# Token rows in f32, GpSimd's weight subtractions in pieces, and the variance term on GpSimd, in an attention and mixture-of-experts block

**Profile.** The page is one execution under the profiler, slowest core; times in us unless marked ns, Lnnn a source line. Parts: engine busy times, 40 slices in busy tenths (PEclk is TensorE's granted clock), DMA queues, the critical chain, the costliest instruction groups (busy, mean ns, idle before and its releaser), DMA issues.

```text
span 476.6 us, 10524 instructions
## 1 busy us (share of the span) xinstructions
PE 386.5 (81%) x3536; PEld 347.3 (73%) x3536; DVE 286.5 (60%) x708; ACT 186.5 (39%) x341; POOL 176.2 (37%) x198
## 2 busy tenths in 40 slices
PE   0734889999788978840199999999999999999990
PEld 0524779999687978830189999989899998887770
DVE  1279796888999999868054445555554444643320
ACT  1354767666567746420033322223233233122210
POOL 6237224343377438558202222222233322231212
PEclk9955775555567557755589999999999999999997
DMA  6998940000011001215312322223222333232101
GB/s 180 331 374 297 373 150 22 12 13 11 12 59 59 11 12 69 81 59 177 98 50 53 57 47 46 46 47 48 46 47 48 56 48 45 36 48 33 23 14 22
DMA packets 31144, 38.86 MB, mean 82 GB/s; under 512 B 3435, under 2 KB 27960, under 8 KB 31096
## 3 DMA queue, kind: packets, MB, share of 16 engines
q1 hardware_dynamic: 22856, 28.38, 18.2%
q0 software_dynamic: 7248, 9.72, 12.3%
q10 hardware_dynamic: 992, 0.09, 0.1%
HBM read 25.28 MB, written 12.90 MB: 80 GB/s over the span
## 4 chain that ended last, share of the span: by engine, by line
PE 66%; DVE 17%; issue 5%; DMA 4%; POOL 4%; ACT 1%; SPq 1%; POOLq 0%; DVEq 0%; ACTq 0%
PE pS L880 23%; PE pP L899 21%; PE pO L741 7%; PE pP L732 4%; POOL token_rows L486 3%; PE pT L792 3%; DVE mx L1123 2%; DMA prob<-in_v_b 2%; DVE xn L1070 2%; DVE prob L1130 1%; PE pS L838 1%; DVE qT L1188 1%; PE pO L857 1%; PE pS L818 1%; DVE rt_c L991 1%
## 5 line engine op out<-in xcount | busy, mean ns | idle before, releaser
L549 POOL DMA_INDIRECT out<-xn,blk_tok x39 | 60.8, 1559 | 178.8 <-ACT xn L682 143.9
L880 PE MATMUL pS<-probT,W 128*128 128x256 f16 (+1 forms) x1104 | 115.9, 260 | 0.1
L899 PE MATMUL pP<-W,hidS 128*128 x936 | 105.9, 273 | 3.4 <-issue 2.9
L880 PEld LDWEIGHTS pS<-probT,W 128*128 x1104 | 98.0, 98 | 13.9 <-issue 0.6
L899 PEld LDWEIGHTS pP<-W,hidS 128*128 128x128 f16 x936 | 90.8, 98 | 15.0 <-issue 4.3
L1282 DVE CAST hidS<-prob 128x512 f16<-128x512 f32 x78 | 33.5, 429 | 104.8 <-PE pP L899 83.5
L673 ACT ACTIVATE prob<-pS 128x512 f32<-128x512 f32 x78 | 46.6, 598 | 96.6 <-PE pS L880 96.6
L510 POOL TENSOR_TENSOR W<-W 128x1024 f16<-128x1024 f32 x20 | 47.1, 2365 | 87.2 <-ACT W L648 87.1
L741 PEld LDWEIGHTS pO<-vbd,probT 128*128 128x128 f32 (+1 forms) x320 | 62.4, 293 | 1.5 <-issue 1.2
L741 PE MATMUL pO<-vbd,probT 128*128 128x51 f32 (+1 forms) x320 | 61.9, 366 | 0.6 <-ACT probT L586 0.3
L1284 DVE TENSOR_TENSOR hidS<-prob,hidS 128x512 f16<-128x512 f32 x78 | 54.0, 692 | 2.7
(11 more groups left out here) (176 smaller groups left out, 432.5 us busy)
## 6 DMA issues: line engine op xcount, KB each, us to landing
W<-in_w SPq DMA_DIRECT2D x16, 1024.0 KB, 5.9
rows<-token_rows SPq DMA_DIRECT2D x39, 132.5 KB, 2.7
X<-in_x SPq DMA_DIRECT2D x4, 512.0 KB, 10.2
out<-X SPq DMA_DIRECT2D x16, 128.0 KB, 1.7
token_rows<-W SPq DMA_DIRECT2D x8, 132.5 KB, 2.2
out<-xn,blk_tok POOLq DMA_INDIRECT x39, 4.0
token_rows<-rows,sloti POOLq DMA_INDIRECT x24, 2.8
prob<-in_wkT SPq DMA_DIRECT2D x1, 256.0 KB
```

The lines of the kernel that those rows point to most:

```text
L549: pool.indirect_dma_start(out=out[:, :], out_offset=bass.IndirectOffsetOnAxis(ap=blk_tok[:, n:n + 1], axis=0), in_=yb[:, i % 2, h, :], in_ ...
L880: mm = pe.matmul(hbank[s % NS][:, m * w:(m + 1) * w], We[:, at(e), k, ws, f * P:(f + 1) * P].rearrange("p o n -> p (o n)"), xT[:, xp, k, : ...
L899: mm = pe.matmul(ybank[i % 2][:, h * D:(h + 1) * D], hidS[:, s % NS, hp, m * w + h * P:m * w + (h + 1) * P], We[:, at(e), 2 + f // (KF // ...
```

**Starting point.**

- median of 3 runs: 474.98 us (474.62 to 475.37)
- the profiled execution's own time: 478.32 us
- its span: 476.6 us
- TensorE busy: 386.5 us, 81%
- VectorE busy: 286.5 us, 60%
- ScalarE busy: 186.5 us, 39%
- GpSimd busy: 176.2 us, 37%
- mean granted TensorE clock: 0.801 of full speed
- chain of waits by engine: TensorE 66%, VectorE 17%, issue 5%, DMA 4%, GpSimd 4%

**Computes.**

```python
x = x + tanh(g_xattn) * xattn(layernorm(x), ctx_1024)      # masked softmax attention
n = layernorm(x)
p = softmax(n @ gate_w)                                    # [tokens, 8]
w, idx = top_k(p, 2); w = w / w.sum()
h = gelu(einsum('bnd,edf->benf', n, w1))                   # 256 -> 1024
y = einsum('benf,efd->bend', h, w2)                        # 1024 -> 256
x = x + tanh(g_ffn) * (the two chosen experts' y, weighted by w)
```

**Patch.** The rows that are scattered and read back hold the 256 features in f32 and no longer as two f16 halves; their size in bytes stays. Tiles are normalised straight into an eight-tile row buffer, and the splits in the attention stage (on ScalarE and GpSimd) go, with the late buffer. In the expert stage the transposes are of f32 (2 per 128 rows for 4 of f16), ScalarE makes the high half from PSUM (`x_high`), and VectorE subtracts for the low half, where it copied both halves before. GpSimd's weight subtractions are cut into four pieces of 256 columns, and the addition of EPS to the variance moves from VectorE to GpSimd. Two of every four scatters of a group are issued at the start of the next step.

```diff
-    RW = 2 * D + 2 + 2 * E
+    RW = D + 1 + E
+    PIECE = 256
...
-        rows = sb("rows", [P, GT, RW], F16)
+        rows = sb("rows", [P, 2 * GT, RW], F32)
-        xn2 = sb("xn2", [P, GT, D], F32)
...
             def step(s, u, grp):
...
-                    pool.wait_ge(row_lo, t0 + GT)
+                    pool.wait_ge(xn2_ready, (grp + 1) * GT)
...
-                    scatter(0, *group)
-                    scatter(1, *group)
+                    scatter(0, grp)
+                    scatter(1, grp)
+                    if grp == NT // GT - 1:
+                        scatter(2, grp)
+                        scatter(3, grp)
+                if u == 0 and s >= 3 * GT:
+                    pool.wait_ge(xn2_ready, min(s - GT, NT))
+                    scatter(2, s // GT - 3)
+                    scatter(3, s // GT - 3)
...
                     for c in (1, 0) if u in POOL_LOW else (1,):
-                        pool.tensor_tensor(W[:, at(t * 2 + c), 1, :].rearrange("p o f -> p (o f)"),
-                                           Wf[:, at(t * 2 + c + 2), :].rearrange("p o f -> p (o f)"),
-                                           W[:, at(t * 2 + c), 0, :].rearrange("p o f -> p (o f)"),
-                                           ALU.subtract).then_inc(w_lo, 1)
+                        for n in range(0, F, PIECE):
+                            ins = pool.tensor_tensor(W[:, s * 2 + c, 1, n:n + PIECE], Wf[:, s * 2 + c + 2, n:n + PIECE],
+                                                     W[:, s * 2 + c, 0, n:n + PIECE], ALU.subtract)
+                        ins.then_inc(w_lo, 1)
...
-                    pool.wait_ge(ve2_done, t + 1)
+                    pool.wait_ge(mv2_done, t + 1)
...
+                    pool.tensor_scalar(ve2[:, a, :], mv2[:, a, 1:2], EPS, None, ALU.add).then_inc(ve2_done, 1)
+                    pool.wait_ge(ve2_done, t + 1)
                     pool.tensor_tensor(rstd2[:, a, :], ve2[:, a, :], neghalf[:, 0:1], ALU.pow).then_inc(rstd2_done, 1)
-                t, r = s - 7, (u + 1) % GT
-                if live(t) and not late(t):
-                    pool.wait_ge(row_hi, t + 1)
-                    pool.tensor_tensor(rows[:, r, D:2 * D], xn2[:, r, :], rows[:, r, 0:D],
-                                       ALU.subtract).then_inc(row_lo, 1)
-                if isinstance(s, int) and s == NT + 2 * UNROLL - 2:
-                    for t in range(NT - GT, NT):
-                        pool.wait_ge(row_hi, t + 1)
-                        pool.tensor_tensor(rows_late[:, t % GT, D:2 * D], xn2[:, t % GT, :], rows_late[:, t % GT, 0:D],
-                                           ALU.subtract).then_inc(row_lo, 1)
...
+            def x_high(i):
+                n = len(units[i]) * D
+                act.wait_ge(xbT_ps, i + 1)
+                if i > 1:
+                    act.wait_ge(h_ps, first_step[i - 1])
+                act.activation(xbT[:, i % 2, 0:n], tbank[i % 2][:, 0:n], ACT.Copy).then_inc(xbT_hi, 1)
+
+            x_high(0)
+            x_high(1)
             gelu(0)
             for i in range(1, NJ):
+                if i + 1 < NJ:
+                    x_high(i + 1)
                 gelu(i)
...
-                    for n in range(2 * KD):
-                        mm = pe.transpose(tbank[i % 2].bitcast(F16)[:, n * w + h * P:n * w + (h + 1) * P],
-                                          xb[:, i % 2, h, n * P:(n + 1) * P], ident16[:, :])
+                    for k in range(KD):
+                        mm = pe.transpose(tbank[i % 2][:, k * w + h * P:k * w + (h + 1) * P],
+                                          xb[:, i % 2, h, k * P:(k + 1) * P], ident[:, :])
...
-                    dve.tensor_scalar(xn2[:, r, :], X[:, at(t), :].rearrange("p o d -> p (o d)"), mv2[:, a, 0:1],
+                    dve.tensor_scalar(rows[:, r, 0:D], X[:, at(t), :].rearrange("p o d -> p (o d)"), mv2[:, a, 0:1],
                                       rstd2[:, a, :], ALU.subtract, ALU.mult).then_inc(xn2_ready, 1)
...
-                    dve.wait_ge(mv2_done, t + 1)
-                    dve.tensor_scalar(ve2[:, a, :], mv2[:, a, 1:2], EPS, None, ALU.add).then_inc(ve2_done, 1)
...
-                dve.tensor_copy(xbT[:, i % 2, 0:2 * KD * w], tbank[i % 2].bitcast(F16)[:, 0:2 * KD * w]).then_inc(xbT_sb, 1)
+                dve.wait_ge(xbT_hi, i + 1)
+                dve.tensor_tensor(xbT[:, i % 2, KD * w:2 * KD * w], tbank[i % 2][:, 0:KD * w], xbT[:, i % 2, 0:KD * w],
+                                  ALU.subtract).then_inc(xbT_sb, 1)
```

More of the change, by code:

```diff
@@ L56, in flamingo_moe_block @@
     sent = [MB // P * sum(len(units[n]) for n in range(i % 2, i + 1, 2)) * 16 for i in range(NJ)]
-    RW = 2 * D + 2 + 2 * E
-    TOK = slice(2 * D, 2 * D + 2)
-    WTS = slice(2 * D + 2, RW)
+    RW = D + 1 + E
+    TOK = slice(D, D + 1)
+    WTS = slice(D + 1, RW)
     NS = 4
@@ L65, in flamingo_moe_block @@
     POOL_LOW = (1,)
+    PIECE = 256
     WCH = 4 * E
     LG = SW
-    xs = nc.dram_tensor("token_rows", [E * CAP, RW // 2], I32).ap()
+    xs = nc.dram_tensor("token_rows", [E * CAP, RW], I32).ap()
     with ExitStack() as ctx:
@@ L131, in flamingo_moe_block @@
         named = setup_view(NU * E, "spare")[0:1, :].rearrange("p (j e) -> p j e", j=NU)
-        zrows = setup_view(RW // 2, "spare").bitcast(F16)
+        zrows = setup_view(RW, "spare")
         weighed = xn[:, :, :].rearrange("p a d -> p (a d)")[:, 0:NU * E].rearrange("p (j e) -> p j e", j=NU)
         upto = setup_view(E * E, "spare").rearrange("p (e k) -> p e k", e=E)
-        uexp, urow, srow = (probT[0:1, GT * RW // 2 + o:GT * RW // 2 + o + n]
+        uexp, urow, srow = (probT[0:1, 4 * D + o:4 * D + o + n]
                             for o, n in ((0, NU), (NU, NU), (2 * NU, E)))
@@ L141, in flamingo_moe_block @@
         xbT = probT[:, 0:4 * D].bitcast(F16).rearrange("p (a n) -> p a n", a=2)
-        rows_late = probT[:, 0:GT * RW // 2].bitcast(F16).rearrange("p (t d) -> p t d", t=GT)
-        yb = xn2[:, 0:4, :].rearrange("p (a h) d -> p a h d", a=2)
+        yb = rows[:, 4:8, 0:D].rearrange("p (a h) d -> p a h d", a=2)
         gate = sb("gate", [P, KD, E], F32)
@@ L158, in flamingo_moe_block @@
         gffn = sb("gffn", [P, 1], F32)
-        iota_i = xn2[:, :, :].rearrange("p a d -> p (a d)")[:, 0:2 * NU].bitcast(I32).rearrange("p (s j) -> p s j", s=2)
+        iota_i = rows[:, :, :].rearrange("p a d -> p (a d)")[:, 0:2 * NU].bitcast(I32).rearrange("p (s j) -> p s j", s=2)
         stat1 = xn2T[:, :, :].rearrange("p a d -> p (a d)")[:, 0:NT * 6].rearrange("p (t s) -> p t s", t=NT)
@@ L184, in flamingo_moe_block @@
         blk_w = sb("blk_w", [P, NU], F32)
-        sloti_late = sb("sloti_late", [P, 2, GT], I32)
-        sloti = sb("sloti", [P, 2, GT], I32)
+        sloti = sb("sloti", [P, 2, 2, GT], I32)
         count = sb("count", [P, E], F32)
@@ L270, in flamingo_moe_block @@
         xn2_ready = sem("xn2_ready")
-        row_hi = sem("row_hi")
-        row_lo = sem("row_lo")
+        xbT_hi = sem("xbT_hi")
+        held_made = sem("held_made")
         xn2T_ps = sem("xn2T_ps")
@@ L480, in stand_in_rows, with scatter @@
                 pool.dma_start(xs[DUMP:DUMP + MB, :], zrows.bitcast(I32)).then_inc(dump_sent, 16)
-                pool.dma_start(out[B * L:B * L + P, :], zrows[:, 0:2 * D].bitcast(F32)).then_inc(dump_sent, 16)
-            def scatter(k, slots, rows):
+                pool.dma_start(out[B * L:B * L + P, :], zrows[:, 0:D]).then_inc(dump_sent, 16)
+            def scatter(k, g):
                 for c in range(2):
                     pool.indirect_dma_start(
-                        out=xs[:, :], out_offset=bass.IndirectOffsetOnAxis(ap=slots[:, c, k:k + 1], axis=0),
-                        in_=rows[:, k, :].bitcast(I32), in_offset=None).then_inc(rows_sent[k], 16)
+                        out=xs[:, :], out_offset=bass.IndirectOffsetOnAxis(ap=sloti[:, g % 2, c, k:k + 1], axis=0),
+                        in_=rows[:, g % 2 * GT + k, :].bitcast(I32), in_offset=None).then_inc(rows_sent[k], 16)
@@ L490, in step @@
             def step(s, u, grp):
-                last = isinstance(grp, int) and grp == NT // GT - 1
-                group = (sloti_late, rows_late) if last else (sloti, rows)
-                if isinstance(s, int) and s == NT + 2:
+                if s == NT + 2:
                     stand_in_rows()
                 if grp is not None and u == 3:
-                    t0 = s - (2 * UNROLL + 3)
-                    pool.wait_ge(row_lo, t0 + GT)
+                    pool.wait_ge(xn2_ready, (grp + 1) * GT)
@@ L498, in step @@
                     pool.wait_ge(slots_ready, grp + 1)
                     pool.wait_ge(row_meta, grp * 2 + 2)
-                    pool.tensor_tensor(held[:, :], neghalf[:, 0:1], neghalf[:, 0:1], ALU.mult)
-                    scatter(0, *group)
-                    scatter(1, *group)
[L504 to L508, removed]
-                    for c in (1, 0) if u in POOL_LOW else (1,):
```

(66 more changed lines are left out.)

**Forecast.** The prediction took VectorE to set most attention steps, GpSimd the gap between stages and TensorE the expert stage. It summed 475.0 - 8 - 2.5 + 0.5 = 465 us, with 457 to 472 in 8 of 10 cases.

**After the run.** The kernel now needs 0.68% less time.

| | before | after |
|---|---|---|
| median | 474.8 us (473.13 to 475.37, 6 runs) | 470.93 us (469.78 to 472.97, 6 runs) |
| ratio | | 0.9932 (95% interval 0.9905 to 0.9959) |
| profiled execution: own time, span | 478.32, 476.6 us | 470.92, 469.0 us |
| mean granted TensorE clock there | 0.801 | 0.79 |
| VectorE busy | 286.5 us | 273.7 us |

The change wins 3.9 us, 0.7%; 10 were forecast. The time lies inside the range of 457 to 472 us, near its end. Ratios and their intervals leave out executions over 1.5% slower than the fastest of the same kernel; medians take in all. The profiled execution of before was 3.5 us above its median and that of after at its median, so the two traces lie 7.6 us apart. I therefore compare lengths of steps and stretches in them, and take the total from the medians.

The account below looks back on a forecast made before the run.

Parts of the forecast that it names:

- 10 were forecast: Whole kernel: from 475.0 us to 465.0 us; chance 0.85 of being faster by over 0.2%.
- 8 us for the attention stage: Attention stage: some 1.2 us off each step that VectorE leads, over seven such steps, gives 8 us.
- seven such steps after 100 us: Attention stage: steps after 100 us counted as led by VectorE, each to get some 1.2 us shorter.
- TensorE might take the lead: Attention stage: TensorE, busy 33.5 of 40 us at clock 0.62, may lead before all 8 us are won.
- The lock: Attention stage: VectorE's normalisation waits for GpSimd's whole 2.79 us subtraction; 256-column pieces return about 0.9 us per step.
- The gap between the stages: Between attention and expert stages: GpSimd's four late subtractions, 2.55 us in the chain, go, winning 2.5 us.
- The expert stage: TensorE is full and transposes cost the same, so no change; ScalarE's copy adds perhaps 0.5 us before the first block.
- the way to the other side: Strongest case for a slower kernel: late inverse deviation and dearer f32 transposes, ending near 479 us; chance of slower 0.10.
- f32 transposes at twice the cost: Expert stage, slower case: f32 transposes cost twice as much at full clock, 0.4 us in each of 23 blocks.
- GpSimd's inverse deviation coming too late: Attention stage, slower case: pieces and two small operations delay GpSimd's inverse deviation until VectorE waits; no separate size given.
- Its 479 us: Whole kernel: the time near which the slower case was said to end.

**Why the forecast of 465 us was too low: TensorE's half-clock step.**

**The main cause.** The kernel got 0.7% faster and not 2%, because in the attention stage TensorE at 1.2 GHz needs 10.40 us for a plain step, and the changed kernel stood at that length wherever VectorE did not need longer; the kernel before had been faster than that in several steps in which TensorE's clock was raised. In the two profiled executions the nine steps from the first that selects experts on (about 110 us) to the stage's last took 91.1 us before and 91.5 after. In four of them, the two that select experts and the ones behind them, which VectorE leads before the change, it won 4.2 us (51.4 to 47.2); the ones behind then stand at TensorE's work too (10.2 us, in the second of them TensorE is busy without a gap). The other five took 4.6 us longer (39.7 to 44.3): three of them took 10.40, 10.40 and 9.97 us, where the kernel before had taken 9.06, 9.60 and 7.74.

That TensorE sets these steps is shown by the trace before, where the same twelve TensorE matmuls return every 10.40 us from 67 to 109 us, by the trace after, where the chain of waits stays on TensorE for a whole step of 10.4 us, and by a run of the changed kernel with two thirds of the query and score products left out: its plain steps fell to 9.41 us and its time from 470.9 to 464.1. The same cut brought a plain step of the kernel before to 9.62 us. So VectorE's path at that clock was no longer than 9.6 us before anything was changed, and what the change takes off it is hidden behind TensorE's 10.40. The kernel before with that cut took 476.8 us, 12.7 apart from the changed one where they were 3.9 apart; a part of that is the clock's, 0.769 on average against 0.780.

**The step of the prediction that failed** is the 8 us for the attention stage: about 1.2 us off each step that VectorE leads, times "seven such steps after 100 us" (which seven it does not say). It counted the steps in which VectorE waited for nobody as steps that VectorE sets, whatever TensorE's clock. In the trace before, those were the two steps with expert selection (14.77 us each) and the ones behind them, and the few in which TensorE had a raised clock and had become the faster of the two. The two selection steps got 1.35 us shorter each and the two behind them 0.80 and 0.71, 4.2 us where 4.8 were forecast; the others won nothing. The forecast did say that TensorE might take the lead, but read only its busy share (33.5 of 40 us, at a mean clock of 0.62) and put no price on it; the 10.40 us period of the earlier steps was the price. That the time still came out inside the range is in part luck: steps 1 to 3, for which the forecast had nothing, got 2.8 us shorter in the traces.

**The clock gave some back.** The mean granted clock of the span was 0.812 in the kernel before (21 runs, later ones) and 0.792 in the changed one (6 runs). As the clock has two levels, 2 x (1 - 0.812) x 471.3 us = 177 us of the span were at half clock before, and 2 x (1 - 0.792) x 469.4 us = 195 us after, by estimate. The time goes with the clock: the kernel before took 468.7 to 470.6 us in its four runs with a mean clock of 0.826 to 0.833, and 472.0 to 475.6 at 0.799 to 0.817. And two executions of the changed attention code, one at 0.73 and one at 0.55 between 60 and 100 us, needed 142.3 and 148.7 us for the same 15 steps.

Runs of nearly the same mean clock say what the change is worth without that. With GpSimd's four late subtractions put back, the changed kernel took 467.5 to 469.3 us in its four runs at 0.811 to 0.815; the kernel before, run together with it, took 472.0 to 474.3 us in its eight at 0.809 to 0.817. The medians lie 5.2 us apart, and the gap's 3 us come on top: by this estimate about 8 us at one clock, not far from the 10 forecast. These runs happened to be granted that clock; nothing set it. That the changed kernel is granted less, and that with fewer matmuls the kernel before was granted nothing above half from 60 us to the end of the stage and got slower, is measured; why TensorE was granted less stays open, and no run here isolates it.

**The lock was right in kind, smaller in size.** The forecast had VectorE's normalisation wait for GpSimd's whole subtraction and win 0.9 us from the pieces. In the changed kernel it fell from 1,348 to 712 ns, 0.64 us, and with the pieces alone from 1.30 to 0.67 us. In the selection steps, where the change won most, it was not the normalisation that waited but two of the selection's small operations: 2.03 and 1.84 us before, 0.71 and 0.39 after. With two thirds of the query and score products left out, the pieces were worth 4.1 us in the kernel before and 4.4 in the changed one. In the full kernel, the pieces alone gave 472.1 us against 474.3, a ratio of 0.9956 whose interval (0.9909 to 1.0002) reaches no change.

**The gap between the stages was right.** 2.5 us were forecast for GpSimd's four late subtractions. From the last tile's softmax reciprocal to the end of the last scatter but one it took 26.8 us before and 23.5 after; with four such subtractions put back, 26.6. This and the two selection steps make up 6 us, more than the 3.9 that the medians show; in the traces, four steps that the kernel before ran partly at a raised clock took 5.35 us back.

**The expert stage was right.** The forecast had no change there but 0.5 us at its start. Four f32 transposes took 0.44 us for eight f16 ones' 0.45 at full clock. ScalarE's new copy (0.60 us) fits into its idle time: from the first product to the end the stage took 237.9 us before (238.66 to 476.6) and 236.8 after (232.19 to 469.0). The start of the stage, from the landing of its second block's rows to the first product, took 1.25 us for 1.08, 0.17 us more where 0.5 were allowed. Of the way to the other side, f32 transposes at twice the cost and GpSimd's inverse deviation coming too late, the second cost VectorE 0.3 us in all between 60 and 220 us. Its 479 us was not worked out: 465 and 23 times 0.4 make 474, and no term gives the rest.

**What to carry to other kernels.**

Before freeing an engine, write down the length of the next engine's own step, at the clock that the stage is granted: a period that repeats to 0.01 us, with the engine never idle, is that length, and no gain elsewhere goes below it. An engine that is the last to finish in a few steps of one execution may be so only because the other had a raised clock there. Compare runs of one mean clock before a small difference is called the change's. Where VectorE's small operations take several times their usual time, look for a long GpSimd instruction that ends with them, and cut it; but expect the time only where VectorE sets the step.

**What the runs showed of the hardware.**

Taking TensorE work away can make a kernel slower: with 8 of 12 query and 16 of 24 score products per tile left out, the granted clock stayed at 0.50 from 60 us to the end of the attention stage and the kernel went from 474.3 to 476.8 us (ratio 1.0064, 1.0034 to 1.0093). And the clock that this stage is granted differs from execution to execution: the kernel before took between 468.7 and 475.6 us in 21 runs, at mean clocks of 0.833 to 0.799.

The gap between the stages is mostly scatters: each indirect scatter of 128 rows held GpSimd for 0.96 us, and the next began 0.30 us later, so the sixteen at the end of the stage took 20.3 of the 24.8 us from the last tile's reciprocal to the end of the last of them (timeline of the changed kernel, 203.15 to 223.47).
